# Supports of the third pair made in the start, from an adjacency of their own, and a float32 neighbour product for the second pair

## What was changed

Batches 4 and 5 (`EARLY`) get buffers of their own for the adjacency (`adj_early`), which take the place of the filter's staging buffers and are filled once those are read; the usual load into the rotating buffers stays, for A. Their weighted rows are made in the start, and TensorE makes both supports after the first pair's conv1 and messages, ahead of the first distances. The results are copied to SBUF (`raw`) by ScalarE and VectorE, and their norms and y1 read them there. The rows of batches 4 to 7 and x of 4 and 5 are loaded earlier. Pair 1 (batches 2 and 3) leaves the general step and has an order of its own on each engine, without supports; its neighbour product is plain float32, as in pair 0 (`FULL = 4`). The calls of the general step (pairs 2 to 6) and of the last pair stand in another order on each engine; what they compute is as before.

```diff
+EARLY = (4, 5)
+
+FULL = 4
...
+        raw = sb("raw", [128, 2, N], where=prep)
...
+        adj_early = [sb(f"adj_early{i}", [128, T, N], where=prep) for i in range(2)]
...
         def support_bank(n):
-            return bank_y if n == 1 else bank_p[1] if n == 2 else bank_s
+            return bank_y if n in (1, 4) else bank_p[1] if n in (2, 5) else bank_s
+
+        def support(n):
+
+            return raw[:, n - 4, :] if n in EARLY else support_bank(n)
...
+            def load_adj_early(b):
+
+                sp.wait_ge(S["filt_vec"], 2)
+                sp.wait_ge(S["filt_copy"], 2)
+                sp.wait_ge(S["filt_pool"], 1)
+                sp.wait_ge(S["filt_cc"], 1)
+                sp.wait_ge(S["filt_pc"], 1)
+                sp.wait_ge(S["sum_sq_done"], AHEAD * T)
+                sp.dma_start(adj_early[b - 4][:], adj_dram[b]).then_inc(S[f"adj_early{b - 4}"], 16)
...
             load_adj(2)
+            load_ahead(0)
+            load_ahead(1)
             sp.dma_start(bms[:].rearrange("p t d -> p (t d)"), b_ms.rearrange("(a c) -> a c", a=1).to_broadcast([128, T * MS])
                          ).then_inc(S["prep_bms"], 16)
             load_adj(3)
+            load_x(4)
+            load_x(5)
             sp.dma_start(gru_st[:], w_gru).then_inc(S["prep_gru"], 16)
-            for c in (0, 1, 4, 5, 2, 3):
+            load_adj_early(4)
+            load_adj_early(5)
+            for c in (4, 5, 2, 3):
                 load_ahead(c)
             for k in range(PAIRS):
...
-                if n >= 2:
-                    pool.wait_ge(S["supp_mm"], n if n > 4 else n - 1)
+                if n >= 2 and n != 5:
...
             roots(0)
+            roots(1)
             channel_rstd()
-            roots(1)
+            channel_vectors()
             front_xt(0)
             roots(2)
             filter_copies(0)
             front_pow_norm(0)
             front_xt(1)
             front_xt(2)
+            filter_copies(1)
             front_xt(3)
             front_pow_norm(1)
-            filter_copies(1)
             front_pow_rstd(1, 0, T)
-            channel_vectors()
+            filter_shared()
+            front_pow_rstd(2, T, 2 * T)
+            roots(3)
             front_pow_norm(2)
-            front_pow_rstd(2, T, 2 * T)
-            filter_shared()
             front_pow_norm(3)
+            front_xt(4)
+            front_xt(5)
             sums(0)
             sums(1)
-            roots(3)
+            front_pow_rstd(3)
             roots(4)
+            front_pow_norm(4)
+            conv_x(0, 0)
             conv_x(0, 1)
-            conv_x(0, 0)
-            front_pow_rstd(3)
-            front_xt(4)
+            front_pow_norm(5)
             tail_x(0)
+            sums(2)
+            sums(3)
+            tail_x(1)
+            tail_pow(1)
+            front_pow_rstd(4)
...
+            def front_raw(n):
+                act.wait_ge(S["supp_mm"], n + 1)
+                act.activation(support(n), support_bank(n)[:], ACT.Copy).then_inc(S[f"raw{n - 4}_done"], 1)
...
+                if b in EARLY and t == 0:
+                    dve.wait_ge(S[f"adj_in{b % 4}"], 32)
...
             def front_support(n):
-                pe.wait_ge(S[f"adj_in{n % 4}"], 16 * (n // 4 + 1))
+                if n in EARLY:
+                    pe.wait_ge(S[f"adj_early{n - 4}"], 16)
+                else:
+                    pe.wait_ge(S[f"adj_in{n % 4}"], 16 * (n // 4 + 1))
+                adj = adj_early[n - 4] if n in EARLY else adj_sb[n % 4]
                 pe.wait_ge(S["xt_done"], n + 1)
-                if n == 3:
-                    pe.wait_ge(S["y1_done"], T)
+                if n in (3, 4, 5):
+                    pe.wait_ge(S["y1_done"], T * (n - 2))
                 elif n % 2 == 0 and n > 2:
                     pe.wait_ge(S["nmlo_done"], n - 2)
                 elif n > 3:
                     pe.wait_ge(S["y1_done"], T * n)
                 for t in range(T):
                     for j in range(T):
-                        last = pe.matmul(support_bank(n)[:, tile(t)], adj_sb[n % 4][:, j, tile(t)], weighted(n)[:, j, :], start=j == 0,
+                        last = pe.matmul(support_bank(n)[:, tile(t)], adj[:, j, tile(t)], weighted(n)[:, j, :], start=j == 0,
...
-                    pe.wait_ge(*((S["msghi_done"], b + 1) if b < 2 else (S["msglo_done"], b - 1)))
+                    pe.wait_ge(*((S["msghi_done"], b + 1) if b < FULL else (S["msglo_done"], b + 1 - FULL)))
                     if i == 0:
                         pe.wait_ge(S["da_done"], b + 2)
                         pe.wait_ge(S["db_done"], b + 2)
-                    else:
+                    elif b != 3:
                         pe.wait_ge(S["y1_done"], T * min(b + 3, B))
                 k = i * T + t
-                if b < 2:
-
+                if b < FULL:
                     pe.wait_ge(S["am_done"], T * b + t + 1)
                     ins = pe.matmul((bank_s if i else bank_y)[:], ms[:, k, 0:128], e[:, i, t, :], start=t == 0, stop=t == T - 1)
                     if t == T - 1:
                         ins.then_inc(S["nmp_mm"], 1)
                     return
...
             front_support(0)
             keep_clock(2)
             keep_clock(2)
+            keep_clock(2)
             front_support(1)
             front_support(2)
             front_support(3)
             front_x1t(0)
             keep_clock(2)
+            front_x1t(1)
             keep_clock(2)
-            keep_clock(2)
-            front_x1t(1)
             main_msg(0)
-            main_msg(1)
             main_conv1(0)
             main_conv1(1)
-            product(0, P10, 0)
-            product(0, P10, 1)
+            main_msg(1)
+            front_support(4)
+            product(0, P00, 0)
+            front_support(5)
+            product(0, P00, 1)
             main_factors(0)
-            product(0, P00, 0)
-            product(0, P00, 1)
             main_factors(1)
-            dist(0, 0)
-            dist(0, 1)
             product(0, P00, 2)
             product(0, P01, 0)
+            dist(0, 0)
+            product(0, P10, 0)
+            dist(0, 1)
...
             gate_x(1, 1)
             gate_c(0, 0)
+            gate_n(0, 0)
+            gate_c(0, 2)
+            gate_n(0, 2)
+            gate_h(1)
             gate_c(0, 1)
             gate_n(0, 1)
-            gate_n(0, 0)
-            gate_h(1)
-            gate_c(0, 2)
-            gate_n(0, 2)
+            front_x1t(3)
             nmp(1, 3)
+            gate_c(1, 0)
+            main_conv1(2)
+            main_msg(2)
+            gate_n(1, 0)
             gate_c(1, 2)
-            gate_c(1, 0)
+            main_msg(3)
+            main_conv1(3)
+            gate_n(1, 2)
+            tail_rows(0)
             gate_c(1, 1)
-            front_x1t(3)
             gate_n(1, 1)
-            gate_n(1, 2)
-            gate_n(1, 0)
+            product(1, P00, 0)
+            main_factors(2)
+            main_factors(3)
```

More of the change, by code:

```diff
@@ L116, in build @@
         db = [sb(f"db{i}", [128, N], F32R) for i in range(2)]
+        prep = ExitStack()
+        raw = sb("raw", [128, 2, N], where=prep)
+        prep.close()
         msg_hi = sb("msg_hi", [128, 2 * T, 128], F32R)
@@ L120, in build @@
         xc_hi = sb("xc_hi", [128, 2, N], F32R)
+        prep = ExitStack()
+        x_five = sb("x_five", [128, T, 128], where=prep)
+        zeros = sb("zeros", [128, N], where=prep)
+        prep.close()
         nm_hi = sb("nm_hi", [128, N], F32R)
@@ L152, in build @@
         x_sq = [sb(f"x_sq{i}", [128, T, 128], where=prep) for i in range(2)]
-        zeros = sb("zeros", [128, N], where=prep)
         level1 = sb("level1", [128, 2, 9, 128], where=prep)
+        prep.close()
+        prep = ExitStack()
+        adj_early = [sb(f"adj_early{i}", [128, T, N], where=prep) for i in range(2)]
         prep.close()
@@ L439, in step @@
                 tail_x(a)
-                if k < PAIRS - 2:
-                    front_xt(c + 2)
-            for k in range(1, PAIRS - 1):
+            for k in range(2, PAIRS - 1):
                 step(k)
+            sums(B - 2)
             tail_x(B - 3)
-            sums(B - 2)
             sums(B - 1)
@@ L677, in _ @@
             logs(1)
+            logs(2)
+            filter_cc()
             front_squares(0)
-            logs(2)
+            conv1_high()
             front_tanh(0)
+            filter_pc()
             filter_high(0)
             front_squares(1)
-            conv1_high()
             filter_high(1)
-            filter_cc()
+            filter_high(2)
             front_tanh(1)
@@ L688, in _ @@
             front_x1(0)
-            gru_high(0)
-            filter_pc()
+            front_squares(3)
             front_x1t(0)
-            filter_high(2)
-            front_squares(3)
             front_x1(1)
             filter_high(3)
+            front_x1t(1)
+            logs(3)
             tanh_table()
+            gru_high(0)
             front_tanh(2)
```

(250 more changed lines are left out.)

440 lines of the change are left out of this document (226 added, 214 removed).

## The program it belongs to

```python
n = norm(x)                                   # row norms
x_tangent = artanh(n) * x / n
support = einsum('bij,bjd->bid', adj, x_tangent)
x = layernorm(x + project(tanh(norm(support)) * support / norm(support)))
# second layer, xc = x transposed
h = relu(bn1(conv1(xc)));  h = bn2(conv2(h))  # conv2: 17 taps, 128 -> 128
x_conv = relu(h + xc).T
s = x @ w_se.T + b_se                         # three features
A = exp(-|s_i - s_j|^2) * adj
msg = relu(x @ w_msg.T + b_msg)
x_nmp = einsum('bnm,bmd->bnd', A, msg)
gi = concat(x_conv, x_nmp) @ w_ih.T + b_ih;  gh = x @ w_hh.T + b_hh
r, z = sigmoid(...), sigmoid(...);  nn = tanh(gi_n + r * gh_n)
x = layernorm(x + (1 - z) * nn + z * x)
```

## Baseline

| | before |
|---|---|
| median of 3 executions | 424.31 us (421.7 to 425.34) |
| the profiled execution: its time, its span | 423.47 us, 421.7 us |
| TensorE busy | 403.9 us (96%) |
| VectorE busy | 353.4 us (84%) |
| ScalarE busy | 294.1 us (70%) |
| GpSimd busy | 163.0 us (39%) |
| bytes moved | 30.98 MB |
| TensorE's share of the chain that ended last | 81% |

### One profiled run, no edit

How to read it: one execution, slowest core, us unless ns; L and a number is a source line. 1 busy time by engine, 2 the same in 40 slices (tenths; PEclk the granted TensorE clock), 3 DMA queues, 4 the chain that set the end, 5 groups by cost and what they waited for, 6 DMA issues and landing times.

```text
span 421.7 us, 7723 instructions
## 1 busy us (share of the span) xinstructions
PE 403.9 (96%) x2576; PEld 354.1 (84%) x2576; DVE 353.4 (84%) x943; ACT 294.1 (70%) x781; POOL 163.0 (39%) x143
## 2 busy tenths in 40 slices
PE   8897999999999999999999999999999999989991
PEld 4684886799988998899988998899988998879880
DVE  7888998799975999679975999679975999689755
ACT  6378997588387774778387784878387784878343
POOL 3587435253325514253324514253324514151211
PEclk9999799999999999999999999999999999999997
DMA  8963011203230050203220040303230010001001
GB/s 303 379 226 123 2 50 75 102 2 119 83 100 1 2 174 26 100 2 117 84 101 0 2 176 25 101 0 110 94 99 2 0 51 2 2 0 51 0 2 51
DMA packets 9590, 30.98 MB, mean 73 GB/s; under 512 B 1104, under 2 KB 1616, under 8 KB 7376
## 3 DMA queue, kind: packets, MB, share of 16 engines
q1 hardware_dynamic: 9552, 30.50, 20.6%
HBM read 26.30 MB, written 4.19 MB: 72 GB/s over the span
## 4 chain that ended last, share of the span: by engine, by line
PE 81%; ACT 6%; DVE 5%; POOL 4%; DMA 1%; issue 1%; SPq 0%; ACTq 0%; POOLq 0%; DVEq 0%
PE bank_q L1520 13%; PE bank_p L1520 12%; PE bank_s L1430 10%; PE bank_p L1415 3%; PE bank_p L1417 3%; PE bank_p L1416 3%; PE bank_d L1535 3%; PE bank_q L1417 3%; PE bank_q L1416 3%; PE bank_q L1415 3%; PE bank_y L1416 2%; PE bank_y L1415 2%; PE bank_y L1417 2%; PE bank_q L1471 2%; PE bank_d L1416 2%; PE bank_d L1417 2%
## 5 line engine op out<-in xcount | busy, mean ns | idle before, releaser
L1430 PE MATMUL bank_s<-xt,adj_sb 128*128 128x128 f32 x416 | 48.6, 275 | 0.0
L1430 PEld LDWEIGHTS bank_s<-xt,adj_sb 128*128 128x128 f32 x416 | 47.5, 192 | 0.7 <-issue 0.7
L1055 DVE TENSOR_TENSOR e<-e,adj_sb 128x512 f32<-128x512 f32 x64 | 43.5, 683 | 0.4
L345 POOL TENSOR_TENSOR xd<-x1t,nn 128x512 f32<-128x512 f32 x15 | 19.7, 1311 | 61.5 <-ACT nn L660 61.5
L319 POOL TENSOR_TENSOR norm<-ss,pow_half 128x4 f32<-128x4 f32 x16 | 23.0, 1440 | 50.4 <-ACT squares L534 50.4
L602 ACT ACTIVATE e<-bank_d 128x512 f32<-128x512 f32 x64 | 37.4, 588 | 1.6 <-PE bank_d L1535 1.1
L1060 DVE TENSOR_TENSOR am_lo<-e,am_hi 128x512 fp32r<-128x512 f32 x56 | 37.6, 681 | 0.8 <-ACT am_hi L608 0.8
L608 ACT ACTIVATE am_hi<-e 128x512 fp32r<-128x512 f32 x56 | 34.9, 629 | 1.1 <-DVE e L1055 0.5
L633 ACT ACTIVATE ghn<-bank_d,der 128x512 f32<-128x512 f32 x16 | 11.0, 689 | 35.0 <-PE bank_d L1417 33.8
L338 POOL TENSOR_TENSOR cv<-u,x1t 128x512 f32<-128x512 f32 x16 | 20.6, 1310 | 33.6 <-DVE u L1072 33.6
L545 ACT ACTIVATE y<-y,nbias,rstd 128x128 f32<-128x128 f32 x64 | 26.3, 482 | 2.3 <-DVE nbias L987 2.3
(11 more groups left out here) (282 smaller groups left out, 1246.2 us busy)
## 6 DMA issues: line engine op xcount, KB each, us to landing
adj_sb<-in_adj_t SPq DMA_DIRECT2D x16, 1024.0 KB, 5.6
out<-y_out SPq DMA_DIRECT2D x15, 256.0 KB, 4.1
x_rows<-in_x SPq DMA_DIRECT2D x14, 256.0 KB, 2.7
x_late<-in_x SPq DMA_DIRECT2D x4, 512.0 KB, 10.1
w_st<-in_w_conv SPq DMA_DIRECT2D x1, 1088.0 KB, 8.2
x_ahead<-in_x SPq DMA_DIRECT2D x2, 512.0 KB, 17.1
gru_st<-in_w_gru SPq DMA_DIRECT2D x1, 576.0 KB, 15.7
x_early<-in_x SPq DMA_DIRECT2D x2, 256.0 KB, 5.9
```

What stands on the lines that cost most here:

```text
L1055: dve.tensor_tensor(e[:, i, t, :], e[:, i, t, :], adj_sb[b % 4][:, t, :], ALU.mult).then_inc(S["am_done"], 1)
L1430: last = pe.matmul(support_bank(n)[:, tile(t)], adj_sb[n % 4][:, j, tile(t)], weighted(n)[:, j, :], start=j == 0, stop=j == T - 1)
```

## Expected

The prediction took TensorE, busy without a pause from 130 to 180 us, as the bound. From 424.3 us it took off 5.4 and added 1.3, giving 420.2, put at 420.0 us, range 414.5 to 425.0.

## On the chip

The kernel now needs 1.4% more time.

The kernel became slower: 429.0 us (428.58 to 430.37, 4 executions) against 423.66 us for the kernel before, measured with it (421.7 to 425.34, 4 executions). The ratio, estimated from all these executions, is 1.0137, 95% interval 1.0104 to 1.017 (the quotient of the two medians is 1.0126). The profiled execution of the changed kernel took 429.32 us, its span was 427.5 us.

The account below looks back on a forecast made before the run.

Parts of the forecast that it names:

- the new order of the later pairs: General step and last pair: TensorE has no gaps to close there, so the reordering was given nothing.
- rival for a slower outcome: Start: batch 4's weighted rows come after 42 us, supports run at low clock, about 427 us; slower by over 1%: 0.17.
- the hole: TensorE around 40 to 50 us: waits and low clock, some 6.1 us; two moved supports regain 5.4 us.
- the float32 product's price: Pair 1's neighbour product on TensorE: 0.86 us a tile against 0.70 for three passes, 8 times 0.16, 1.3 us.

## Afterwards

### Why the prediction was wrong

The forecast was 420.0 us (range 414.5 to 425.0, 0.48 for faster by over 1%); measured were 429.0 us, a ratio of 1.0137 (1.0104 to 1.017).

The main cause is the new order of the calls in the general step and in the last pair. From the start of batch 4's first convolution (conv1) to the end it took 289.8 us before and 295.0 us after: 5.3 of the 5.8 us that the span grew by. The period from pair to pair grew from 47.54 to 48.31 us; five such pairs make 3.9 us, which leaves 1.4 us for the last pair. With only these orders put back, the kernel took 422.4 us against 421.89 us for the kernel before beside it, a ratio of 1.0008 (0.9983 to 1.0033), and 47.54 us a pair; with only these orders put into the kernel before, it was 1.016 (1.0101 to 1.0219) and 48.32 us a pair.

**The step that failed most** is the sentence that the new order of the later pairs counts for nothing, since TensorE has no gaps to close there. A full engine has no gap to close, but any change of order around it can open one. The prediction looked only for gain there and left the other direction out; its rival for a slower outcome lay in the start alone. What should have been compared is what each engine does ahead of the value that TensorE needs next. In VectorE's new order `tail_gate` and `tail_o`, the gate arithmetic of the previous pair (0.69 and 0.68 us), stand around the features and so ahead of db, the factor that the first distance reads; before, they stood behind it. On the traces, counted from the step's conv1, the cast that makes db started 7.8 us in before (234.80 - 227.00) and 9.4 us in after (238.49 - 229.07), and the first distance moved from 9.1 (236.06 us) to 10.2 us (239.31 us). Two moves on VectorE alone, which put the features ahead of `tail_gate` and `factor_b` (the call that makes db) ahead of `tail_stats`, brought the cast to 8.6 us after conv1 (235.10 - 226.55), though `tail_gate` and `tail_o` stayed ahead of it, the period to 47.82 us and the ratio to 1.0067 (1.0034 to 1.0099). So 0.49 of the 0.77 us a pair is shown to be VectorE's order; the other 0.28 is shown to lie in the orders, but only 0.18 of it has a name, a product that waits for VectorE's h_lo of the pair's second batch, and no run separates the orders of ScalarE, GpSimd and TensorE. The last pair's 1.4 us, with pair 6 taken as the others, belong to the orders too, since with the old ones they are gone (from batch 12's conv1 to the end 99.6 us before, 101.8 after, 99.4 with the old orders back); two waits of TensorE, 1.36 us for ScalarE's h and 0.68 us for uv, stand at its head, where one of 0.93 us for uv and one of 0.52 us for an exponential stood before. These differ by 0.6 us, so more than half of the 1.4 us has no name.

By the Trainium skill (TensorE: Matmul & The Clock Gate, Part 2, Step-by-step: what each phase is for) matmuls stay in program order and only weight loads are pulled ahead. The trace agrees for the matmuls: the distance at 239.31 us came late, and the product that follows it in TensorE's order started at 239.98 us.

**A second step failed, but not the one that counted the hole.** The prediction took 5.4 us as regained from the hole of waits and low clock around 40 to 50 us, and 1.3 us as the float32 product's price, 4.1 us faster in all. That part held in the main, in mechanism and in size: from TensorE's first message matmul of batch 0 to batch 4's conv1 the kernel before took 96.79 us, the changed one 93.04 us, and with the old orders of the later pairs 93.09 us, so 3.7 us less, in which the new orders of the first two pairs have a share that no run separates. The supports fill 43.27 to 51.0 us at a granted clock of 1.00, where the mean of 40 to 50 us had been 0.66, and the waits of 2.52 and 0.87 us are gone. Not all of the hole stayed filled: three new waits for VectorE's factors stand behind it, 1.21 us at 54.80 us, 0.52 us at 94.43 and 0.26 us at 96.03. With 16 squares on ScalarE moved out of the way of the first, that one went and a wait of 1.31 us for ScalarE's shared part came in its place, and the time stayed the same (0.9991, 0.9968 to 1.0013, against 1.0008). ScalarE is busy for 10.00 us of 50 to 60 and 9.77 of 60 to 70 us of the changed kernel.

What the prediction put at nothing, without a reason, is what the new order of the start costs ahead of that first message matmul. The two traces with the old start have it at 35.13 and 36.99 us, the four with the whole new start at 37.20, 37.89, 37.97 and 39.42 us, about 2 us later in the mean. The first support starts at 9.26 and 9.15 us with the old start, at 10.90 to 11.55 us with the new. In the changed kernel ScalarE loads a table for 1.28 us (at 6.62 us) between the squares and the logs of batch 0, so VectorE ends their artanh at 9.20 us (7.93 before), and GpSimd's small channel-vector operations, up to 10.42 us, stand ahead of the weighted rows that need it. With the table loaded first, the channel vectors later and part of VectorE's filter work later the first support started at 9.50 us, but a new wait of 6.20 us on ScalarE came with it and the kernel took 430.86 us; so what the delay costs the whole kernel isn't shown by a run of its own. With the new start and pair 1 and the old later orders the kernel is level with before (1.0008, which is -0.7 to +1.4 us), where the sum for that part had been 4.1 us faster. So 3.7 us gained and about 2 us lost leave more than 1 us that single traces can't place.

**The float32 product's 1.3 us** was right: the prediction took 0.86 us for a tile of the neighbour product in place of 0.70 us for three float32r passes, 8 tiles long, and a tile takes 0.87 us in the new trace.

**The rival for a slower outcome** was that the weighted rows of batch 4 come after 42 us and the supports run at the low clock. The rows did come late, GpSimd finished them at 43.17 us, but TensorE waited only 0.16 us for them and the clock stayed at 1.00: conv1 and the messages had been put ahead of the supports and kept it busy. The time it named, 427 us, lies near the measured one for a reason that it didn't name.

**The profile's spread.** In the changed kernel's trace ScalarE's first squares of batches 2 and 3's rows stand at 10.54 us, 2.1 us later than in the trace before (8.44 us), while other traces with the new start have 8.34, 8.36 and 8.68 us. So points near the start differ by about 2 us between single traces for that alone. The later first message matmul isn't only this: the trace with 8.34 us, a little earlier than the 8.44 us before, still has it at 37.20 us, 2.1 us later than before. The period from pair to pair is free of this: 47.54 and 47.54 us with the old orders, 48.31, 48.31 and 48.32 us with the new.

### What to carry to other kernels

When TensorE is full, look in a reordering diff for what each other engine now does before the next value that TensorE needs, and count its durations there; a loop body that loses 0.8 us loses it in each round. Measure the period between equal points of the loop, since a change in it shows far below the spread of the whole kernel's time. Before work is moved into a hole of one engine, ask which engine made the hole: if that one is full, part of the hole comes back a little later. And count what preparing the moved work delays ahead of the hole: here 3.7 us were gained behind a point that itself came about 2 us later.

### What the runs showed of the hardware

A VectorE operation on 24 elements took 1.21 us in the middle of the new step (`square`, at 232.71 us), where the same operation at 49.76 us took 0.17. It ends when a GpSimd operation ends that began just before it. GpSimd's timeline of the kernel after:

```profile
232.60 1.27 POOL L380 TENSOR_TENSOR xd<-x1t,nn 128x512 f32<-128x512 f32 x1
...
235.27 1.01 POOL L366 TENSOR_TENSOR h<-h 128x384 f32<-128x384 f32 x1
```

The first ends at 233.87 us and VectorE's square at 233.92; the second ends at 236.28 us and VectorE's `uv<-square,uv` (235.34 us, 1.01 us long, quoted in the section on the result) at 236.35. The kernel before had such meetings too: its `square` at 232.00 us took 0.52 us and its `uv` of 48 elements at 232.45 us 1.34 us, beside GpSimd's 1.29 us from 232.44 us. Against the 0.17 and 0.20 us that these operations take at 49.76 and 49.85 us, that is about 1.5 us of VectorE ahead of the first distance. In the kernel after, the `square`, a `uv` of 48 elements at 234.52 us (0.74 us) and the `uv` at 235.34 us make about 2.4 us. So part of the lateness of db may be this; no run separates it from the order of VectorE's own calls. By the Trainium skill (SBUF — State Buffer, Who interferes with whom) a VectorE instruction with two SBUF inputs contends with a GpSimd instruction that reads SBUF, and which of the two was issued first decides who waits. The trace agrees in these cases: where GpSimd had begun first, a tiny VectorE operation took until GpSimd's was over.
